# Cross-attention in steps of two batches, context in six double buffers of 8 KB for each partition

### What is the reference?

```python
def cross_attn(x, context, Wq, Wk, Wv):
    Q = x @ Wq
    K, V = (context @ Wk, context @ Wv)
    energy = jnp.einsum('bqd,bkd->bqk', Q, K)
    Sk = energy.shape[-1]
    lengths = jnp.sum(energy[:, 0] != 0, axis=-1)
    kidx = jnp.arange(Sk)
    pad = kidx[None, None, :] >= lengths[:, None, None]
    energy = jnp.where(pad, NEG_INF, energy)
    score = jax.nn.softmax(energy / np.sqrt(DK), axis=-1)
    return jnp.einsum('bqk,bkd->bqd', score, V)
...
z = cross_attn(x, context, Wq2, Wk2, Wv2)
x = layer_norm(x + z, ln2_g, ln2_b)
```

### What was edited?

One step takes two batches, one in each half of the columns and partitions, with all 1601 keys. The context comes in pieces of 512 keys for both batches (two transfers of 8 KB for each partition) into six homes, five of them used in turn; a piece is released when its own matmuls are done. The 65 tail columns and the 65 tail rows have buffers of their own, the rows filled up with zeros to 128 partitions. The exchange of maxima and sums and the addition of two partial outputs are gone. The value rows of tile 6 are computed within the values of the last pair. Removed lines of the functions printed above are left out below.

```diff
-KH = KT // 2
-KA = KH * P + TAIL
+PAIRS = B // 2
+PIECES = KT // 4
+RINGS = 5
...
-PIECES = ((0, 512, 512), (512, KA - 512, KH * P - 512))
-WIDE = [n // 2 % 2 for n in range(B)]
-LATE = {1: (0, 0, 2), 2: (0, 2, 4), 3: (1, 0, 2), 4: (1, 2, 4), 5: (2, 0, 4), 6: (3, 0, 2), 7: (3, 2, 4)}
-VALUE = {9: 0, 10: 1, 11: 2, 12: 3, 13: 4, 14: 5, 16: 6}
+VALUE = {5: (0, 1), 6: (2, 3), 7: (4, 5)}
 ATANH_TERMS = 9
+LATE_BANKS = (6, 7, 1, 6)
...
-        CW = (KT + 1) * D
-        nat = [at(j * CW, KT + 1, D) for j in range(2)]
+        context_at = [[at(o, 4, D) for o in two] for two in ((21504, 23552), (0, 2048), (17408, 19456), (8704, 10752), (4096, 6656),
+                                                                 (27712, 29760))]
+        row_tails = [[at(o, D) for o in two] for two in ((25600, 26112), (6144, 12800))]
+        column_tails = [[at(26624 + 520 * j + 260 * half, DC, TAIL) for half in range(2)] for j in range(2)]
+        both_tails = [at(26624 + 520 * j, 2 * DC * TAIL) for j in range(2)]
         qT = at(13312, DC, T)
-        cT = [at(o, DC, SK) for o in (23812, 17408)]
-        es, kpad = at(30216, KA + 1), at(31050, KA + 1)
-        pts, osb = at(31884, KH + 1, P), at(32780, D)
+        es, kpad = at(27664, SK), at(29266, SK)
+        pts, osb = at(30868, KT + 1, P), at(32532, D)
...
+        def home(g):
+            return RINGS if g == 2 else (g - (g > 2)) % RINGS
+        def fill(g):
+            return 1 if g == 2 else (g - (g > 2)) // RINGS + 1
+        def last_in(g):
+            k = g - 1 - RINGS
+            return k if k < 2 else k + 1
...
+            loads = [0]
+            def load_piece(rows, p, piece):
+                g = loads[0]
+                loads[0] += 1
+                if g > RINGS:
+                    sp.wait_ge(piece_used, last_in(g) + 1)
+                for half in range(2):
+                    n, to = 2 * p + half, context_at[home(g)][half]
+                    if rows:
+                        keys = a["ctx"][n, 0:KT * P, :].rearrange("(p k) d -> p k d", k=KT)
+                        load(to, keys[:, 4 * piece:4 * piece + 4, :], context_in[home(g)])
+                    else:
+                        load(to, a["ctxT"][n * PIECES + piece].rearrange("p (c k) -> p c k", c=DC), context_in[home(g)])
+            def load_columns(p):
+                for piece in range(PIECES):
+                    load_piece(False, p, piece)
+                load(both_tails[p % 2], a["ctx_tails"][p], column_tail_in[p % 2])
+            def load_rows_of(p):
+                for half in range(2):
+                    load(row_tails[p % 2][half], a["row_tails"][p, half], row_tail_in[p % 2])
+                for piece in range(PIECES):
+                    load_piece(True, p, piece)
             for i in range(NT):
                 wait_filled(sp, "v", i)
+            load_piece(False, 0, 0)
+            load_piece(False, 0, 1)
+            load(both_tails[0], a["ctx_tails"][0], column_tail_in[0])
             for i in range(NT):
                 wait_filled(sp, "z", i)
+            loads[0] = 3
+            for piece in range(PIECES):
+                load_piece(False, 1, piece)
+            load(both_tails[1], a["ctx_tails"][1], column_tail_in[1])
+            for c in range(DC):
+                wait_filled(sp, "m2", c)
+            loads[0] = 2
+            load_piece(False, 0, 2)
+            loads[0] = 2 * PIECES
+            load_rows_of(0)
+            for p in range(2, PAIRS):
+                load_columns(p)
+                if p == 5:
                     sp.wait_ge(late_q, DC)
                     for k in range(DC):
                         load(z2_raw[k], a["dense_units"][k], u_in[k])
+                load_rows_of(p - 1)
+            load_rows_of(PAIRS - 1)
+            sp.wait_ge(piece_used, 2 * PAIRS * PIECES - 4)
...
+            used = [0]
+            def scores(p):
+                if p:
+                    pe.wait_ge(shifted, p)
+                else:
                     for c in range(DC - 1):
                         wait_evacuated(pe, "q", c)
+                if p == PAIRS // 2:
+                    pe.wait_ge(late_q_out, DC)
+                for piece in range(PIECES + 1):
+                    if piece < PIECES:
+                        g = used[0]
+                        used[0] += 1
+                        pe.wait_ge(context_in[home(g)], 32 * fill(g))
+                        columns_in = context_at[home(g)]
+                    else:
+                        pe.wait_ge(column_tail_in[p % 2], 16 * (p // 2 + 1))
+                        columns_in = column_tails[p % 2]
                     for d in range(DC):
+                        if p == 0 and piece == 0 and d == DC - 1:
                             wait_evacuated(pe, "q", DC - 1)
+                        for half in range(2):
+                            n, w = 2 * p + half, 512 if piece < PIECES else TAIL
                             mm = nc.tensor.matmul(ps[half * S:half * S + S, 2 + piece, 0:w], qT[:, d, n * S:(n + 1) * S],
+                                                  columns_in[half][:, d, :], start=(d == 0), stop=(d == DC - 1))
+                    mm.then_inc(piece_used if piece < PIECES else e_done, 1)
...
+                for t in range(KT):
+                    if t == 0 and p >= 2:
+                        pe.wait_ge(o_evac, p - 1)
+                    if t == 4:
+                        pe.wait_ge(misc_read, p + 1)
+                        if p:
+                            pe.wait_ge(tail_evac, p)
+                    if t == 8:
+                        if p < PAIRS // 2:
+                            pe.wait_ge(late_q_out, p + 1)
+                        for i in VALUE.get(p, ()):
+                            if i is not None:
+                                pe.wait_ge(z2_read, i + 1)
+                    mm = nc.tensor.transpose(ps[:, (7, 0, 1)[t // 4], (t % 4) * P:(t % 4 + 1) * P],
+                                             es[:, t * P:(t + 1) * P], ident[:])
+                    if t % 4 == 3:
+                        mm.then_inc(pt_done, 1)
...
+            def tail_and_count(p):
+                if p:
+                    pe.wait_ge(pt_evac, 3 * (p - 1) + 2)
+                    mm = nc.tensor.transpose(ps[0:TAIL, 0, 0:P], es[:, KT * P:SK], ident[:])
+                if p < PAIRS:
+                    pe.wait_ge(cnt_done, p + 1)
+                    mm = nc.tensor.matmul(ps[:, 0, P:P + 1], first_rows[:], s_cnt[:, p % 2:p % 2 + 1], start=True, stop=True)
                 mm.then_inc(misc_done, 1)
...
+            def values(p):
+                for t in range(KT):
+                    if t % 4 == 0:
+                        g = used[0]
+                        used[0] += 1
+                        pe.wait_ge(context_in[home(g)], 32 * fill(g))
+                        pe.wait_ge(pt_evac, 3 * p + t // 4 + 1)
+                    if t == 0 and p:
+                        pe.wait_ge(o_copied, p)
+                    for half in range(2):
+                        mm = nc.tensor.matmul(ps[half * S:half * S + S, 6, :], pts[:, t, half * S:half * S + S],
+                                              context_at[home(g)][half][:, t % 4, :], start=(t == 0), stop=False)
+                    if t % 4 == 3:
+                        mm.then_inc(piece_used, 1)
+                    if t == 3 and p == PAIRS - 1:
+                        value_rows(NT - 2, 3 * PAIRS)
+                pe.wait_ge(tail_evac, p + 1)
+                pe.wait_ge(row_tail_in[p % 2], 32 * (p // 2 + 1))
+                for half in range(2):
+                    mm = nc.tensor.matmul(ps[half * S:half * S + S, 6, :], pts[0:TAIL, KT, half * S:half * S + S],
+                                          row_tails[p % 2][half][0:TAIL, :], start=False, stop=True)
+                mm.then_inc(pv_done, 1)
+            for p in range(PAIRS + 1):
+                if p < PAIRS:
+                    scores(p)
+                if p == 0:
+                    late_transposes(4, NT - 1)
+                    tail_and_count(0)
+                    late_transposes(NT - 1, NT)
+                    late_queries(0)
+                    continue
+                transpose_probabilities(p - 1)
+                if p >= 2:
+                    transpose_output(p - 2)
+                tail_and_count(p)
+                if p < PAIRS // 2:
+                    late_queries(p)
+                ahead, behind = VALUE.get(p, (None, None))
+                if ahead is not None:
+                    value_rows(ahead, 3 * p)
+                values(p - 1)
+                if behind is not None:
+                    value_rows(behind, 3 * p)
...
+            def probabilities_out(p):
+                for b in range(3):
+                    act.wait_ge(pt_done, 3 * p + b + 1)
+                    nc.scalar.copy(pts[:, 4 * b:4 * b + 4, :],
+                                   ps[:, (7, 0, 1)[b], :].rearrange("p (t q) -> p t q", q=P)).then_inc(pt_evac, 1)
```

(249 more changed lines are left out.)

134 lines of the change are left out of this document (16 added, 118 removed).

### What does the profiler show before the change?

How to read it: one execution, slowest core, us unless ns; L and a number is a source line. 1 busy time by engine, 2 the same in 40 slices (tenths; PEclk the granted TensorE clock), 3 DMA queues, 4 the chain that set the end, 5 groups by cost and what they waited for, 6 DMA issues and landing times.

```text
span 1002.2 us, 14420 instructions
## 1 busy us (share of the span) xinstructions
PE 985.2 (98%) x5412; PEld 775.0 (77%) x5412; DVE 615.4 (61%) x1147; ACT 393.6 (39%) x631; POOL 216.4 (22%) x202
## 2 busy tenths in 40 slices
PE   8999999999999999999999999999999999999998
PEld 4886444445454458878888888999999999999997
DVE  6368543444656465896556667777656656656666
ACT  2332221222111144355576752544544445445441
POOL 2053400002000026464412124630000000000051
PEclk9999999999999999999999999999999999999999
DMA  9809699999999933033311100696674756645553
GB/s 295 318 1 375 245 361 417 405 417 394 411 391 416 384 108 85 1 85 98 113 48 37 32 11 8 235 295 197 209 199 145 202 167 198 182 155 183 154 149 133
DMA packets 45959, 206.91 MB, mean 206 GB/s; under 512 B 5760, under 2 KB 16256, under 8 KB 41680
## 3 DMA queue, kind: packets, MB, share of 16 engines
q1 hardware_dynamic: 40256, 187.95, 52.9%
q0 software_dynamic: 5648, 18.22, 5.5%
HBM read 190.04 MB, written 16.12 MB: 206 GB/s over the span
## 4 chain that ended last, share of the span: by engine, by line
PE 85%; DVE 7%; DMA 6%; issue 1%; ACT 0%; SPq 0%; POOL 0%; DVEq 0%; ACTq 0%
PE ps L486 59%; PE ps L621 7%; PE ps L650 7%; DMA big<-in_ctxT 3%; DMA big<-in_ctx 2%; DVE stats L1316 2%; PE ps L480 2%; PE ps L598 1%; PE ps L952 1%; PE ps L979 1%; PE ps L654 1%; PE ps L631 1%; PE ps L856 1%; PE ps L493 1%; PE ps L532 1%; DMA xr<-in_x 1%
## 5 line engine op out<-in xcount | busy, mean ns | idle before, releaser
L486 PE MATMUL ps<-x,w 128*128 128x320 f32 x1536 | 235.5, 309 | 0.0
L486 PEld LDWEIGHTS ps<-x,w 128*128 128x128 f32 x1536 | 228.0, 188 | 0.4
L1847 DVE TENSOR_TENSOR w<-big,w 128x1536 fp32r<-128x1536 f32 x64 | 112.1, 1753 | 78.3 <-ACT w L1250 78.3
L486 PE MATMUL ps<-hsplit,w 128*128 128x320 f32 x672 | 107.7, 309 | 0.0
L1250 ACT CAST w<-big 128x1536 fp32r<-128x1536 f32 x64 | 94.3, 1475 | 29.4 <-PE ps L486 26.9
L486 PEld LDWEIGHTS ps<-hsplit,w 128*128 128x128 f32 x672 | 100.8, 188 | 0.1
L486 PE MATMUL ps<-xcT,u 128*128 128x512 f32 x432 | 98.2, 389 | 0.0
L621 PE MATMUL ps<-big 128*64 128x512 f32 (+2 forms) x512 | 95.9, 500 | 1.6 <-DMA big<-in_ctxT 0.9
L486 PEld LDWEIGHTS ps<-xcT,u 128*128 128x128 f32 x432 | 81.0, 188 | 17.0 <-DVE xcT L1628 0.2
L650 PE MATMUL ps<-big 128*64 128x512 f32 x384 | 86.4, 597 | 2.0 <-DMA big<-in_ctx 1.9
L621 PEld LDWEIGHTS ps<-big 128*64 128x64 f32 x512 | 43.4, 136 | 53.1 <-issue 39.8
(11 more groups left out here) (338 smaller groups left out, 1542.9 us busy)
## 6 DMA issues: line engine op xcount, KB each, us to landing
big<-in_ctxT SPq DMA_DIRECT2D x16, 3202.0 KB, 18.8
big<-in_ctx SPq DMA_DIRECT2D x16, 3072.0 KB
big<-in_w_units SPq DMA_DIRECT2D x64, 768.0 KB, 4.5
big<-in_dense_units SPq DMA_DIRECT2D x41, 256.0 KB, 2.7
xs<-big POOLq DMA_DIRECT2D x1, 5120.0 KB, 17.4
big<-in_gate_units SPq DMA_DIRECT2D x12, 384.0 KB, 3.0
hr<-xs SPq DMA_DIRECT2D x28, 160.0 KB, 5.8
ys<-big POOLq DMA_DIRECT2D x28, 160.0 KB, 5.5
```

The lines of the kernel that those rows point to most:

```text
L486: mm = nc.tensor.matmul(dst, lhs[x], rhs[w], start=start and x + w == 0, stop=stop and x == 1)
L1847: V.tensor_tensor(wsplit[f % RING][1][:], wraw[f % RING], wsplit[f % RING][0][:].bitcast(F32), ALU.subtract).then_inc(w_low, 1)
```

### How fast was the old version?

| what | value |
|---|---|
| time, median of 3 (lowest to highest) | 1004.72 us (1004.12 to 1005.21) |
| the profiled execution's own time | 1003.91 us |
| its span | 1002.2 us |
| PE busy | 985.2 us (98%) |
| DVE busy | 615.4 us (61%) |
| ACT busy | 393.6 us (39%) |
| POOL busy | 216.4 us (22%) |
| mean DMA rate over the span | 206 GB/s, 206.91 MB in all |
| score matmuls (L621) | 95.9 us busy, idle before 1.6 us, of which DMA in_ctxT 0.9 |
| value matmuls (L650) | 86.4 us busy, idle before 2.0 us, of which DMA in_ctx 1.9 |

### Faster or slower?

New time over old: 0.998, so close to no change.

The changed kernel takes 1001.79 us (median of 20 executions, 1001.16 to 1002.94) against 1003.73 us (1002.20 to 1007.28, also 20) before: a ratio of 0.998 with a 95% interval of 0.9973 to 0.9986. It is faster, by about 2 us where 6.5 were forecast.

A forecast was written before the change was run, and what follows sets the result against it. TensorE and the DMA engines were both taken to bound cross-attention, allowing 358 and 356 us; with some waits it ends near 359.5 instead of 366.3. 1004.7 less 6.5 gives 998.2 us, between 993 and 1004.

The forecast's parts named there:

- The zero rows that fill up the tails: Context transfers: zero rows of the tails add 2 MB to load, 5 us of extra bytes if not hidden.
- the queue restart near 116 us: Context queue restarts when the first piece is used, 12 MB loaded, 95 MB left; at 405 GB/s ends near 351 us.
- the transfers allow the stage to end at 356 us: Cross-attention end: queue done near 351 us, last piece and its tail some 5 us more; TensorE allows 358.
- 359.5 was forecast: Cross-attention end, with some waits between the DMA and TensorE limits: near 359.5 us instead of 366.3.
- 5 to 6 us of work: TensorE in cross-attention: net saving of 0.7 us for a pair of batches, 5 to 6 us for eight pairs.
- the scores of the 65 tail columns: Scores on TensorE: eight matmuls of 65 columns cost an estimated 1.3 us a pair with their weight loads.
- 0.86, 0.44 and 0.4 less 1.3: TensorE per pair, us: value tails paired save 0.86, half the output transposes 0.44, fewer exchanges about 0.4; tail-column scores cost 1.3.
- what follows the stage move up unchanged: After cross-attention: the TensorE work that follows moves up unchanged, so 1004.7 less 6.5 is 998.2 us.
- The prediction's strongest way to the other side: Cross-attention: waits starve both limits, about 1.2 us at each of eight pairs plus 5 us extra bytes: 1008 us; slower 0.10.

### Why was the prediction wrong?

The main cause: transfers, and not TensorE, set the end of the changed cross-attention. The changed kernel took 1001.8 us; with half of its value rows left out, so that TensorE waits for no context, it took 986.3. The change took 11.5 us of work from TensorE, twice the forecast, and longer waits for transfers gave 9.0 us of that back. The zero rows that fill up the tails, which the prediction took for a cost, are what makes the sum a gain at all.

Right: the change is faster, TensorE and the queue of context transfers both bound the cross-attention, and the change takes work from TensorE. The forecast gain was 6.5 us, the measured one about 2, and the two terms missed in opposite directions.

1. The prediction had the queue restart near 116 us, run on at 405 GB/s and end near 351 us, so that the transfers allow the stage to end at 356 us. This step failed, and it is the main error. The queue did restart at 116.67 us, but only five of the six homes are used in turn, and the third row piece could not be issued until 135 us. Up to 170 us the queue moved 17.4 MB, where 405 GB/s would have moved 21.6. It then ran at 418 GB/s, faster than assumed, and the last packet of a context piece started at 355.0 us. Nor did the stage end with the last piece and 5 us more: TensorE's last wait for context ended at 339.7 us, at the third row piece of the last pair but one, and 24.6 us of values, value rows and transposes followed it to the last values at 364.3 us, where 359.5 was forecast. TensorE's waits for context grew from 2.8 to 12.5 us. With a sixth home in turn (and the tails and the rounding of the next weights moved) the kernel took 995.5 us, 6.1 us less than the changed one.

2. It had the filling of the tails cost 2 MB, 5 us of the queue. The bytes are right, the sign is wrong. With 65 rows instead of 128 the changed kernel took 1009.5 us, 5.6 us slower than the kernel before; with the filling alone added the kernel before took 997.6 us, 6.2 us faster. So the filling is what makes the measured change a gain: it is worth 7.5 us in the changed kernel. The rest of the change loses 5.6 us where neither kernel has the filling, and 4.3 us where both have it. A tail transfer of 65 rows slows those around it: packets of 8 KB then take up to about 600 ns instead of 312 (a hundredth of them more), in bursts at each tail, and the rate of a full queue falls from 421 to 378-390 GB/s at the same busy share. With 80 rows it is the same (1010.2 us).

3. It had TensorE lose 5 to 6 us of work. The term was mis-sized. With half of the value rows left out, so that no transfer is waited for, the kernel before took 997.8 us and the changed one 986.3: 11.5 us. By the chain of waits, two steps of one batch take 25.9 us (a step with value rows is 15.75 us of which 2.78 are theirs, in the kernel before with filled tails), and one step of two batches 24.4 us: 1.5 us a pair, where the prediction put 0.7. The term that was most off is the scores of the 65 tail columns: an estimated 1.3 us, for which no row was named, measured 0.43 us a pair (scores of 10.77 us with them, two times 5.17 us before). The prediction's own terms, 0.86, 0.44 and 0.4 less 1.3, add up to 0.4 and not to 0.7.

4. It had what follows the stage move up unchanged. This held: the last value rows began at 367.23 us instead of 369.36, 2.1 us earlier, and the span is 2.1 us shorter (1000.1 against 1002.2).

The sum as measured, from the first scores to the last value rows: the stage takes 256.7 us before and 254.2 after, and with half of the value rows left out 250.2 and 238.7. So TensorE has 11.5 us less of work, the transfers cost 15.4 us instead of 6.4, 9.0 more, and the stage began 0.4 us later: 2.1 us. The waits that the profiles name, 2.8 and 12.5 us, are only part of what the transfers cost: TensorE's busy time is longer too in the runs that are short of context (985.2 against 980.7 us before, 973.2 against 969.0 after).

Against the kernel before with filled tails, whose last context packet started at 345.6 us, the changed queue ended 9.4 us later. From 75 to 170 us it moved 31.1 MB (the rates of the stretches times their lengths) against 33.5, an estimated 5.7 us at 419 GB/s. From 170 to 330 us it moved 418 GB/s against 427, an estimated 3.4 us over the rest. Why the full queue is slower there was not tried; the one has packets of 8 KB, the other of 24 and 25 KB.

The prediction's strongest way to the other side, a gap of 1.2 us at each of eight pairs, is close to what came: 12.5 us of waits are 1.6 us a pair. The kernel still got faster, because TensorE lost twice the work and the filled tails cost nothing. The 1008 us given for that case hold the gaps alone (998.2 and 9.6), without the 5 us of extra bytes that it names too.

The slow packets have a likely reading.

### What carries over to other kernels?

Where a full queue feeds the kernel, a transfer of fewer than 128 partitions can cost more than its bytes, because it slows the full ones beside it (shown here for 65 and 80 partitions): look for stretches in which the busy share stays at 1.0 and the rate falls, and try the transfer filled up. Count the buffers that are really used again, in order, with the time at which each comes free; one that is used once adds to the first fill and nothing to the depth. Try a side change of the loads on the old kernel alone, too: here the filling by itself (997.6 us) beat the whole change (1001.8 us). And when TensorE is relieved in a stage that transfers bound as well, the bound to work out is that of the queue: its bytes, its rate and above all its idle time at the start.

### What was not expected of the hardware?

A transfer of 65 or 80 partitions within a full queue brought the rate down from 421 to about 385 GB/s over 20 us, with the DMA share unchanged at 1.01 to 1.03. Filling it to 128 brought the kernel 6.2 us (before) and 7.5 us (after) with 2.06 MB more to move.

TensorE's clock can fall while it waits for context. In the changed kernel with tails of 65 rows (stretches of 5 us):

```profile
215.00:220.00 5.00, 4.08 (x20) 1.17 (x16) 0.00 (x0) 0.69 (x1) 0.00 (x0) 1.00 1.01 419
220.00:225.00 5.00, 3.65 (x16) 1.06 (x16) 0.00 (x0) 0.00 (x0) 0.00 (x0) 1.00 1.05 379
225.00:230.00 5.00, 4.09 (x12) 1.30 (x14) 0.00 (x0) 0.00 (x0) 0.00 (x0) 0.66 1.01 319
```

After two stretches with TensorE busy 4.08 and 3.65 of 5 us the granted clock was 0.66 in the next: 3.4 us of it at 1.2 instead of 2.4 GHz. With tails of 80 rows it fell twice in the profiled execution (0.70 at 225 to 230 us, 0.66 at 345 to 350). In the changed kernel it stayed at 1.00 throughout the stage, though TensorE was busy only 3.69 and 3.68 of 5 us in two stretches in a row (235 to 245 us). What decides between the two is open.
